# Two-layer audio tower on one core: denominators folded into Walsh-turned values, and a new order of slots in the attention

### What is the reference?

```python
q = x @ Wq; k, v = split(x @ Wkv)
q = q.reshape(b, n, 16, 16).transpose(0, 2, 1, 3) * scale
k = k.reshape(b, n, 16, 16).transpose(0, 2, 1, 3)
v = v.reshape(b, n, 8, 32).transpose(0, 2, 1, 3)
attn = softmax(einsum('bhid,bhjd->bhij', q, k), axis=-1)
attn = attn.reshape(b, 8, 2, n, n)
attn = attn[:, :, 0] - lam * attn[:, :, 1]
out = einsum('bhij,bhjd->bhid', attn, v)
mu = mean(out, axis=-1); var = var(out, axis=-1)
out = (out - mu) * rsqrt(var + LN_EPS) * ln_gamma + ln_beta
out = out * (1.0 - LAMBDA_INIT)
out = out.transpose(0, 2, 1, 3).reshape(b, n, 256)
return (out * sigmoid(x @ Wg + bg)) @ Wout + bout
```

### What does the change do?

The 32 value columns of each head are turned by a Walsh transform of their weights (five steps of sums and differences on VectorE in the front stage). The transform's first column is left out and holds ones, so that the first of a head's 32 result rows is the denominator and the others are the centered values. The matmuls against the ones are gone. VectorE spreads the row of denominators over its 32 partitions, ScalarE inverts for two groups at once, VectorE scales both, and GpSimd weights the second and adds. The variance is taken from the Walsh rows, and TensorE expands them back with one more constant matrix. Queries and keys are projected three batches ahead. GpSimd does all splits of the maxima in the loop. The slots have new places.

```diff
-    average = np.kron(np.eye(128 // VH), np.full((VH, VH), 1.0 / VH)).astype(np.float32)
+    walsh = np.ones((1, 1))
+    while len(walsh) < VH:
+        walsh = np.block([[walsh, walsh], [walsh, -walsh]])
+    walsh[:, 0] = 0
+    average = np.kron(np.eye(128 // VH), np.full((VH, VH), 1.0 / VH ** 2) * (np.arange(VH) > 0)[:, None]).astype(np.float32)
+    expand = np.kron(np.eye(128 // VH), walsh.T / VH).astype(np.float32)
...
-                act.wait_ge(values_centered, 1)
+                act.wait_ge(values_turned, 10)
...
-                vec.wait_ge(weights_in, 32)
-                heads = WF[:, 2 * 256:3 * 256].rearrange("p (h v) -> p h v", v=VH)
-                chain.link(nc.vector.tensor_reduce(WM8[:], heads, AX.X, ALU.add))
-                nc.vector.scalar_tensor_tensor(out=heads, in0=WM8[:].unsqueeze(2).broadcast_to([128, 8, VH]), scalar=-1.0 / VH,
-                                               in1=heads, op0=ALU.mult, op1=ALU.add).then_inc(values_centered, 1)
-
-                vec.wait_ge(consts_in, 64)
+                vec.wait_ge(weights_in, 64)
+                for n in range(5):
+                    step = VH >> (n + 1)
+                    src, dst = ((WV[:], WF[:, 512:768]), (WF[:, 512:768], WV[:]))[n % 2]
+                    src = src.rearrange("p (a s b) -> p s a b", s=2, b=step)
+                    dst = dst.rearrange("p (a s b) -> p s a b", s=2, b=step)
+                    after(vec, values_turned, 2 * n)
+                    nc.vector.tensor_tensor(dst[:, 0], src[:, 0], src[:, 1], ALU.add).then_inc(values_turned, 1)
+                    nc.vector.tensor_tensor(dst[:, 1], src[:, 0], src[:, 1], ALU.subtract).then_inc(values_turned, 1)
...
-            ones = sa("ones", [128, VH])
-            IN = [sa(f"IN{p}", [128, NTP]) for p in range(2)]
-            AH = sa("AH", [128, 4, NTP])
+            IN = [sa(f"IN{g}", [128, 2, NTP]) for g in range(2)]
+            AH = sa("AH", [128, 2, 2, NTP])
...
-            SLOT = {"turn second half": 1, "queries": 2, "keys": 1, "values": 6, "variances": 10, "turn first half": 10,
-                    "output": 15, "inverse 2": 0, "queries copied": 3, "keys copied": 2, "inverse 3": 3, "second half copied": 1,
-                    "values copied": 6, "squares": 8, "inverse 0": 7, "rstd": 10, "first half copied": 11,
-                    "inverse 1": 12, "scale 2": 2, "queries second": 5, "keys second": 4, "scale 3": 6,
-                    "split first half": 8, "scale 0": 9, "head norm": 11, "scale 1": 14, "residual": 15}
+            SLOT = {"turn second half": 2, "keys": 1, "queries": 4, "values": 14, "variances": 9, "expansion": 12, "turn first half": 11,
+                    "output": 15, "second half copied": 3, "keys copied": 2, "queries copied": 5, "keys second": 7, "queries second": 8,
+                    "values copied": 15, "inverse 1": 4, "squares": 9, "rstd": 10, "inverse 0": 13, "first half copied": 12,
+                    "spread 1": 2, "scale 1": 5, "spread 0": 10, "head norm": 13, "scale 0": 15, "residual": 0}
...
             def schedule(eng, prologue, step, epilogue):
 
                 prologue()
-                step(Signal(0, 0), True, True, False)
-                step(Signal(0, 1), True, True, True)
-                with eng.Fori(0, B // 2 - 2) as i:
-                    step(Signal(i, 2), True, True, True)
-                    step(Signal(i, 3), True, True, True)
-                step(Signal(0, B - 2), False, True, True)
-                step(Signal(0, B - 1), False, False, True)
+                step(Signal(0, 0), True, True, True, False)
+                step(Signal(0, 1), True, True, True, True)
+                with eng.Fori(0, B // 2 - 3) as i:
+                    step(Signal(i, 2), True, True, True, True)
+                    step(Signal(i, 3), True, True, True, True)
+                step(Signal(0, B - 4), True, True, True, True)
+                step(Signal(0, B - 3), False, True, True, True)
+                step(Signal(0, B - 2), False, False, True, True)
+                step(Signal(0, B - 1), False, False, False, True)
                 epilogue()
...
+            def split_max(eng, ops, chain, t, g, passed):
+
+                after(eng, max_turned, t.n * 2 + (g - 1))
+                wait_apart(eng, maxes_taken, t.n * 16 + HALF * (g + 1), passed)
+                nm = NM[:, HALF * g:HALF * g + HALF].rearrange("p h j -> p j h")
+                part = NP[:, g]
+                chain.at = t.n * 3
+                chain.link(ops.tensor_copy(part[:, :, 0, :], nm))
+                chain.step(ops.tensor_tensor(NR[g][:], nm, part[:, :, 0, :], ALU.subtract))
+                wait_apart(eng, chain.sem, chain.at, passed)
+                chain.link(ops.tensor_copy(part[:, :, 1, :], NR[g][:]))
+                ops.tensor_tensor(part[:, :, 2, :], NR[g][:], part[:, :, 1, :], ALU.subtract).then_inc(max_parts[g], 1)
...
+                def step(b, front, stacks, nxt, tail):
+                    if nxt and not (isinstance(b.n, int) and b.n == 0):
+                        stack(b.next(1), 1)
                     max_rows(b, 1)
+                    if stacks:
+                        stack(b.next(2), 0)
                     if front:
-                        park(b.next(2))
-                        stack(b.next(2), 0)
+                        park(b.next(3))
                     if nxt:
                         max_rows(b.next(1), 0)
-                    if front:
...
                 def project_q(t):
 
-                    after(pe, max_copied, t.n * 2 - 2)
...
                 def project_k(t):
 
-                    after(pe, h_updated, t.n - 3)
+                    after(pe, h_updated, t.n - 4)
...
+                def expand_heads(t):
+
+                    pe.wait_ge(act_chain2, t.n + 1)
+                    for g in range(2):
+                        mm = nc.tensor.matmul(PS[:, 6, NTP * g:NTP * g + NTP], expand[:], O[:, g, :], start=True, stop=True)
+                    mm.then_inc(expanded, 1)
+
...
-                def values(t, q, piece):
-
-                    half, j = divmod(piece, 2)
-                    if piece == 0:
-                        pe.wait_ge(exps_ready, t.n * 16 + (4 * q + 4))
-                        if q == 0:
-                            pe.wait_ge(v_copied, t.n + 1)
-                        after(pe, quad_scaled, t.n * 4 + (q - 1))
-                    rows = TP if j == 0 else LAST
-                    for c in range(4):
-                        head = 4 * (q // 2) + c
-                        w = V[t.p][0:rows, j, VH * head:VH * head + VH] if half == 0 else ones[0:rows, :]
-                        mm = nc.tensor.matmul(PS[32 * c:32 * c + 32, 4 + q % 2, NTP * half:NTP * half + NTP], w, EX[q % 2][0:rows, c, j, :], start=(j == 0), stop=(j == 1))
-                    if piece == 3:
-                        mm.then_inc(quad_done, 1)
+                def values(t, q):
+
+                    pe.wait_ge(exps_ready, t.n * 16 + (4 * q + 4))
+                    if q == 0:
+                        pe.wait_ge(v_copied, t.n + 1)
+                    if q % 2 == 0:
+                        after(pe, pair_scaled, t.n * 2 + (q // 2 - 1))
+                    for j, rows in enumerate((TP, LAST)):
+                        for c in range(4):
+                            head = 4 * (q // 2) + c
+                            mm = nc.tensor.matmul(PS[32 * c:32 * c + 32, 4 + q // 2, NTP * (q % 2):NTP * (q % 2) + NTP],
+                                                  V[t.p][0:rows, j, VH * head:VH * head + VH], EX[q % 2][0:rows, c, j, :], start=(j == 0), stop=(j == 1))
+                    mm.then_inc(quad_done, 1)
...
+                    project_q(Signal(0, 2))
+                    project_k(Signal(0, 2))
...
                 def v_copy(t):
                     act.wait_ge(v_done, t.n + 1)
                     after(act, quad_done, t.n * 4 - 4)
-                    nc.scalar.activation(V[t.p][:].rearrange("p j f -> p (j f)"), PS[:, 7, :], ACT.Copy).then_inc(v_copied, 1)
+                    heads = [a.rearrange("p (h v) -> p h v", v=VH)[:, :, 1:VH] for a in (V[t.p][:].rearrange("p j f -> p (j f)"), PS[:, 7, :])]
+                    nc.scalar.activation(heads[0], heads[1], ACT.Copy).then_inc(v_copied, 1)
...
-                def inverse(t, q):
-                    act.wait_ge(quad_done, t.n * 4 + (q + 1))
-                    after(act, quad_scaled, t.n * 4 + (q - 1))
-                    chain2.at = t.n * 4 + q
-                    chain2.link(nc.scalar.activation(IN[q % 2][:], PS[:, 4 + q % 2, NTP:2 * NTP], ACT.Ln))
-                    nc.scalar.activation(IN[q % 2][:], IN[q % 2][:], ACT.Exp, scale=-1.0).then_inc(inv_ready, 1)
+                def inverse(t, g):
+                    act.wait_ge(sums_spread, t.n * 2 + (g + 1))
+                    chain2.at = t.n * 2 + g
+                    chain2.link(nc.scalar.activation(IN[g][:], IN[g][:], ACT.Ln))
```

(198 more changed lines are left out.)

33 lines of the change are left out of this document (13 added, 20 removed).

### What does the profiler show before the change?

How to read it: one execution, slowest core, us unless ns; L and a number is a source line. 1 busy time by engine, 2 the same in 40 slices (tenths; PEclk the granted TensorE clock), 3 DMA queues, 4 the chain that set the end, 5 groups by cost and what they waited for, 6 DMA issues and landing times. The chain is left out here.

```text
span 698.0 us, 15648 instructions
## 1 busy us (share of the span) xinstructions
PE 547.6 (78%) x5111; PEld 353.1 (51%) x5111; DVE 466.4 (67%) x966; ACT 453.8 (65%) x984; POOL 159.1 (23%) x160
## 2 busy tenths in 40 slices
PE   4505768999999999999999992749601877897996
PEld 2404334556565565666556641718501545665674
DVE  0687557877777777777777734665696677856354
ACT  1776746898887888888888873627522445664563
POOL 0402114453322233332223040300273012100000
PEclk9856989999999999999999996559955997999998
DMA  8000735344445434344444101000013311100000
GB/s 133 0 0 2 180 93 138 103 111 111 118 112 137 133 98 116 108 114 114 137 131 100 45 3 24 4 1 0 5 26 72 80 38 30 28 9 11 13 11 15
DMA packets 62934, 47.19 MB, mean 68 GB/s; under 512 B 28391, under 2 KB 56498, under 8 KB 62770
## 3 DMA queue, kind: packets, MB, share of 16 engines
q1 hardware_dynamic: 61642, 46.20, 26.3%
q10 hardware_dynamic: 1256, 0.53, 0.3%
HBM read 30.59 MB, written 15.72 MB: 66 GB/s over the span
## 5 line engine op out<-in xcount | busy, mean ns | idle before, releaser
L930 DVE TENSOR_REDUCE NM<-PS 128x2 f32<-128x510 f32 x256 | 169.3, 685 | 79.9 <-PE PS L707 78.3
L845 ACT ACTIVATE EX<-PS 128x512 f32<-128x512 f32 x256 | 148.4, 593 | 54.2 <-PE PS L716 51.9
L716 PE MATMUL PS<-QS,KS 99*128 99x256 bf16 x512 | 99.3, 277 | 7.6 <-DMA QS<-MT 6.2
L707 PE MATMUL PS<-KS,QS 96*128 96x255 bf16 x512 | 98.3, 274 | 4.3 <-DVE NM L930 3.0
L716 PEld LDWEIGHTS PS<-QS,KS 99*128 99x128 bf16 x512 | 38.1, 98 | 66.4 <-issue 41.1
L731 PE MATMUL PS<-EX,V 128*32 128x256 f32 (+1 forms) x1024 | 68.7, 385 | 0.0
L731 PE MATMUL PS<-EX,ones 128*32 128x256 f32 (+1 forms) x1024 | 68.7, 385 | 0.0
L707 PEld LDWEIGHTS PS<-KS,QS 96*128 96x128 bf16 x512 | 48.0, 98 | 16.6 <-DVE NM L930 8.2
L1029 POOL TENSOR_TENSOR O<-AH 128x256 f32<-128x256 f32 x32 | 23.3, 729 | 140.1 <-DVE AH L951 140.0
L557 POOL TENSOR_TENSOR QR<-QR,QP 128x512 f32<-128x512 f32 x28 | 32.5, 1162 | 98.3 <-ACT QR L805 98.0
L731 PEld LDWEIGHTS PS<-EX,V 128*32 128x32 f32 (+1 forms) x1024 | 27.2, 109 | 23.8 <-issue 12.6
(11 more groups left out here) (300 smaller groups left out, 1109.0 us busy)
## 6 DMA issues: line engine op xcount, KB each, us to landing
parts_scratch<-QP SPq DMA_DIRECT2D x32, 384.0 KB, 3.0
QS<-parts_scratch SPq DMA_DIRECT2D x32, 192.0 KB, 3.2
KS<-parts_scratch SPq DMA_DIRECT2D x32, 192.0 KB, 3.3
QS<-parts_scratch SPq DMA_DIRECT2D x32, 128.0 KB, 3.0
KS<-parts_scratch SPq DMA_DIRECT2D x32, 128.0 KB, 3.1
QS<-parts_scratch SPq DMA_DIRECT2D x32, 64.0 KB, 2.9
KS<-parts_scratch SPq DMA_DIRECT2D x32, 64.0 KB, 2.9
WF<-k SPq DMA_DIRECT2D x2, 657.0 KB, 6.9
```

What stands on the lines that cost most here:

```text
L707: mm = nc.tensor.matmul(PS[:, s % 2, NTP * j:NTP * j + NT], QS[t.p][0:STACK, s, TP * j:TP * j + TP], KS[t.p][0:STACK, s, 0:NT], start=True ...
L716: mm = nc.tensor.matmul(PS[:, 2 + s % 2, NTP * j:NTP * j + NTP], KS[t.p][:, ORDER[s], TP * j:TP * j + TP], QS[t.p][:, ORDER[s], :], start= ...
L845: nc.scalar.activation(EX[s // 4 % 2][:, s % 4].rearrange("p j t -> p (j t)"), PS[:, 2 + s % 2, :], ACT.Exp).then_inc(exps_ready, 1)
L930: nc.vector.tensor_reduce(NM[:, s, :], PS[:, s % 2, :].rearrange("p (j k) -> p j k", j=2)[:, :, 0:NT], AX.X, ALU.max, negate=True).then_in ...
```

### How fast was the old version?

| | |
|---|---|
| time, median of 3 runs (lowest to highest) | 702.76 us (699.84 to 705.29) |
| time of the profiled execution | 699.82 us |
| its span in the trace | 698.0 us |
| busy: PE, DVE, ACT, POOL (share of the span) | 78%, 67%, 65%, 23% |
| `values`, matmuls against V, whole kernel | 1024 instructions, 68.7 us |
| `values`, matmuls against the ones, whole kernel | 1024 instructions, 68.7 us |

### Faster or slower?

The edit cost 4.7% of the run time.

| | before | after |
|---|---|---|
| time, median | 701.55 us (699.84 to 705.29, 4 runs) | 737.06 us (731.01 to 738.98, 4 runs) |
| span of the profiled execution | 698.0 us | 734.0 us |
| first to last exponential of the attention | 97.5 to 417.3 us | 99.6 to 449.8 us |
| one batch, (last - first) x 16 / 255 | 20.07 us | 21.97 us |

The kernel is slower: the ratio is 1.047, with a 95% interval of 1.043 to 1.051. Of the 36.0 us more in the span, 30.4 lie between the first and the last exponential, 2.1 ahead of the first, and 3.1 between the last and the final update of the residual (430.0 against 465.6 us).

The account below looks back on a forecast made before the run. TensorE at 16.0 and ScalarE at 15.8 us, coupled, were taken to bound a batch at 17.4 instead of 20.0 us: 2.6 us saved in some 15.5 batches, 40 us, against about 3 us added, giving 665 us, range 648 to 686.

Parts of the forecast that it names:

- TensorE loses 5.0 us of matmuls against the ones and gains 1.0 for the expansion: Attention loop, per batch: TensorE drops from 20.0 us to about 16.0 us of work.
- ScalarE comes to 15.8 us per batch, VectorE to 14.9, GpSimd under 12: Attention loop: ScalarE 16.6 to 15.8 by wider inverses, VectorE unchanged at 14.9, GpSimd from 6.0 to at most twice that.
- Two engines at 16.0 and 15.8 us won't both run full; I take 17.4 us per batch: Attention loop: TensorE and ScalarE, coupled through two score buffers each way, take 17.4 us per batch, 2.6 us saved.
- Slower only if the splits on GpSimd deliver the maxima late: 20.3 us per batch, 711 us: Attention loop: splits queued behind joins and thirds stall TensorE, then ScalarE, at both halves; 0.05 chance of slower.
- About 3 us more before and after the loop: Outside the loop: ten Walsh steps, a third batch split beforehand and a longer tail add about 3 us.

Follow-up runs that it names:

- GpSimd's order and the slots mended: Changed kernel with second join ahead of the queries' left part on GpSimd, squares at slot 8, variances 10, queries' second part 10: 676.5 us, one run.
- GpSimd's order changed alone: Changed kernel with second join ahead of the queries' left part, queries' second part at slot 10, squares and variances both at 9: 720.95 us, another chip.

### Why was the prediction wrong?

Forecast were 665 us, measured 737.06. The main cause of the loss is one wait that the new order of slots makes: it puts ScalarE's squares and TensorE's variance product, which reads them, into the same slot, 9, where they stood at 8 and 10 before. TensorE runs ahead of ScalarE by about a slot, so at this place it must let ScalarE catch up: 2.1 us in each of the first twelve batches. Behind eleven of these waits its granted clock falls, to 0.50 to 0.66 in the mean of the next 4.0 us. With the variance reading other data the kernel took 682.2 instead of 737.06 us; with nothing but these two slots two apart again, 687.2 us on another chip, where the kernel before took 697.79 instead of 701.55 us; with the wait filled by matmuls whose results nobody reads 717.97 us, which puts about 19 of the 55 us on the clock and the rest on the wait.

- *TensorE loses 5.0 us of matmuls against the ones and gains 1.0 for the expansion.* Right. With GpSimd's order and the slots mended the values took 16.6 + 16.0 us in 6.5 batches, 5.0 per batch where values and ones took 10.0, and the expansion 6.2 us in six.
- *ScalarE comes to 15.8 us per batch, VectorE to 14.9, GpSimd under 12.* About right: 16.27, 14.13 and 9.42 us in the batch of 22.55 us. The scaling on GpSimd took 924 ns, not the addition's 730, and eight small instructions for the splits 1.7 us. No sum of busy times set the batch, but the second scaling stands in the chain that ends in the squares.
- *Two engines at 16.0 and 15.8 us won't both run full; I take 17.4 us per batch.* This is the step that failed. The sum counted work and gave the coupling between the engines a flat 1.4 us, worked out from no row. The new table of slots was at hand, and I didn't lay each producer's slot beside its consumer's. The batch took 21.97 us in the mean. Even without the wait it is 18.6, with smaller waits left on TensorE: 1.0 us per batch for the copied maxima ahead of the queries' projection, and 0.4 for exponentials.
- The sum also took for granted that the clock stays at 1.00, by using the durations of a saturated TensorE. A kernel whose TensorE is no longer full has room for gaps, and here a gap brought a second price.
- *Slower only if the splits on GpSimd deliver the maxima late: 20.3 us per batch, 711 us.* The engine named was not the main cause. TensorE shows one wait for the split maxima in the whole loop, 3.4 us, and none from 200 to 320 us, and with GpSimd's order and the slots mended the kernel ran at 676.5 us, all splits still on GpSimd. What GpSimd did delay was the second join, behind the left part of the queries. With the join put ahead, and a copy of ScalarE's moved from ahead of the squares to behind them, one run took 720.95 us: 10 to 16 us less than the change, depending on whether the kernel before on that chip (697.79 us) is allowed for or not.
- *About 3 us more before and after the loop.* Measured: 2.1 + 3.1 us, 5.2 together.

The Trainium skill, "TensorE: Matmul & The Clock Gate", section "HAM oscillation — how this bites in real kernels", tells of a wait that recurs in every tile, so that TensorE begins each tile's work throttled; there the wait is for transfers. This trace agrees in the main, with a wait for another engine: the clock fell behind eleven of twelve waits of 2.1 us, and stayed at 1.00 behind one.

What stays open: how much of the 10 to 16 us of that run came from the earlier join and how much from the moved copy, why the clock fell behind some waits of one length and not behind others, and whether the wait for the copied maxima can be moved away as well. No run shows any of the three.

### What carries over to other kernels?

When a change takes work off the engine that limits, it can also take away what hid waits; lay the slots of each producer and its consumer on two in-order engines side by side before believing a sum of busy times. A consumer placed in the slot of its producer makes the engine that runs ahead give up its lead there, once per round. And test a suspected fall of the clock by filling the gap with work that nobody needs: if the kernel gets faster, the clock is part of the price.

### What did the runs show of the hardware that was not expected?

- A gap of 2.1 us on TensorE, with full clock up to it, was followed by 4.0 us at a mean granted clock of 0.59. Sixteen value matmuls took 1.93 us there and 1.07 us at full clock. Of the twelve gaps of this length in the trace, one was followed by 1.00 throughout.
- Gaps of 1.46 to 1.49 us in the same place, with GpSimd's order changed alone, were followed by the lower clock in five of twelve cases: 0.57 over the 4.0 us behind one, 1.00 behind the one before it.
- 1.92 us of useless matmuls in this gap, once per batch, made the kernel 19.1 us faster.
- On GpSimd the multiplication of 128x256 values by a scalar per partition (one tensor read) took 924 ns, longer than the addition of two tensors of that size, 725 ns.
